# The last two steps of a pipelined compressed-interaction network written out in an order of their own

### Which function is being tuned?

```python
e = jnp.stack([tbl_0[ids[:, 0]], ..., tbl_38[ids[:, 38]]], axis=1)   # (1024, 39, 16)
x0 = xk = e
for idx, (W, b) in enumerate(params):                # W: (39, fields of xk, 128)
    z = jnp.einsum('bhd,bkd,hks->bsd', x0, xk, W) + b[None, :, None]
    z = jax.nn.relu(z)
    if idx != n_layers - 1:
        half = z.shape[1] // 2
        xk = z[:, :half, :]
        direct.append(z[:, half:, :])
    else:
        direct.append(z)
z = jnp.sum(jnp.concatenate(direct, axis=1), axis=-1)                 # (1024, 256)
h = jnp.concatenate([z, dense_ctx], axis=1)                           # 272 wide
h = jnp.maximum(h @ W_top1 + b_top1, 0.0)                             # 512
h = jnp.maximum(h @ W_top2 + b_top2, 0.0)                             # 256
y = h @ W_top3
```

### What does the change do?

The loop over steps now ends with step 31. Steps 32 and 33 are written out on TensorE, VectorE and ScalarE. In step 32 all of tile 31's layer 2 comes ahead of most of tile 30's layer 3, which is now finished inside the step. The spread copy of the last tile's layer 3 input goes to the idle buffer x1_spread. In step 33 the parts of top layer 1 that need no layer 3 result are put ahead of tile 31's layer 3, into z[0] and z[1]; the other part follows behind it. Top layer 2 goes into half_prod's banks, top layer 3 into z[0]; the relus are shared by ScalarE and VectorE.

```diff
             def spread_x2(t):
-                if t > 0:
+                last = t == TILES - 1
+                if last:
+                    sp.wait_ge(half_made[1, 4], HALVES * TILES)
+                elif t > 0:
                     sp.wait_ge(half_made[2, 2], HALVES * t)
...
+                dst = x1_spread if last else x2_spread
+                sp.dma_start(dst[:].rearrange("p j n -> p (j n)"), src).then_inc(x2_landed, 16)
...
+            def last_top1(b, ahead):
+                if ahead:
+                    pe.wait_ge(direct_summed, TILES)
+                    pe.wait_ge(dense_landed[b % 2], 16 * (b // 2 + 1))
+                    pe.wait_ge(left_z[0], TILES)
+                    pe.wait_ge(left_z[1], TILES)
+                else:
+                    pe.wait_ge(direct2_summed, TILES)
+                for m in range(TOP1 // P):
+                    ps = z[m // 2][:, m % 2 * TOP_N:(m % 2 + 1) * TOP_N]
+                    cols = slice(m * P, (m + 1) * P)
+                    if ahead:
+                        nc.tensor.matmul(ps, wt1_sb[:, 0, cols], pooled[:, b % 2, 0, :], start=(m % 2 == 0), stop=False)
+                        mm = nc.tensor.matmul(ps, wt1d_sb[:, cols], dense_sb[:, b % 2, :], start=False, stop=False)
+                    else:
+                        mm = nc.tensor.matmul(ps, wt1_sb[:, 1, cols], pooled[:, b % 2, 1, :], start=False,
+                                              stop=(m % 2 == 1))
+                        if m % 2 == 1:
+                            mm.then_inc(h1_done, 1)
+
+            def last_top2(b):
+                pe.wait_ge(half_lo_made[2, 2], HALVES * TILES)
+                for n, k in enumerate((0, 2, 1, 3)):
+                    if k < 2:
+                        pe.wait_ge(h1_ready, 4 * b + k + 1)
+                    else:
+                        pe.wait_ge(last_ready, k - 1)
+                    for m in range(TOP2 // P):
+                        mm = nc.tensor.matmul(half_prod[:, m, 0:TOP_N], wt2_sb[:, k, m * P:(m + 1) * P], h1[:, k, :],
+                                              start=(n == 0), stop=(n == TOP1 // P - 1))
+                        if n == TOP1 // P - 1:
+                            mm.then_inc(last_done, 1)
...
-            for s in range(TILES + 3):
+            for s in range(TILES):
...
+            s = TILES
+            high(s - 1, 2, 4)
+            half_high(s - 1, 2, 2, 1)
+            half_low(s - 1, 2, 2, 1)
+            high(s, 1, 0, start=True)
+            low(s - 1, 2, 4, stop=True)
+            half_high(s, 1, 1, 0)
+            whole(s, 1, 2)
...
+            half_high(s, 1, 4, 1)
+            half_low(s, 1, 4, 1, stop=True)
+            high(s, 2, 1)
+            whole(s, 2, 3)
...
+            low(s, 2, 4, stop=True)
+
+            s, last = TILES + 1, TOPS - 1
+            last_top1(last, True)
+            whole(s, 2, 0, start=True)
+            high(s, 2, 1)
+            high(s, 2, 4)
+            half_high(s, 2, 2, 0)
+            low(s, 2, 1)
+            half_low(s, 2, 2, 0)
+            whole(s, 2, 3)
+            half_high(s, 2, 2, 1)
+            low(s, 2, 4)
+            half_low(s, 2, 2, 1, stop=True)
+            last_top1(last, False)
+            last_top2(last)
+            last_top3(last)
...
+            s = TILES
+            half_product(s - 1, 2, 2, 1)
+            product(s, 1, 0)
+            half_lo_part(s - 1, 2, 2, 1)
+            half_product(s, 1, 1, 0)
...
+            product(s, 2, 1)
+            half_lo_part(s, 1, 4, 1)
+            product(s, 2, 3)
...
+            sum_direct(s - 1)
+            half_lo_part(s, 2, 2, 1)
+
+            s = TILES + 1
+            product(s, 2, 0)
+            product(s, 2, 1)
+            product(s, 2, 4)
+            half_product(s, 2, 2, 0)
+            product(s, 2, 3)
...
+            def relu(dst, src, col):
+                nc.vector.tensor_scalar(dst, src, bias_sb[:, col:col + 1], 0.0, ALU.add, ALU.max).then_inc(last_ready, 1)
...
+            hi_part(s, 2, 1)
+            take_slice(s, 2, 2)
+            leave(s, 1)
+            half_hi_part(s, 2, 2, 0)
```

### What does the profiler show before the change?

One profiled execution on the slowest core, in us unless ns is written; L12 is line 12 of the kernel. 1 busy time (PEld: TensorE's weight loads), 2 busy tenths in 40 slices (PEclk: granted clock), 3 DMA queues, 4 the chain that ended last, 5 costly groups with the idle time before them and its releaser, 6 DMA issues.

```text
span 1286.9 us, 12593 instructions
## 1 busy us (share of the span) xinstructions
PE 1214.3 (94%) x4080; PEld 773.3 (60%) x4080; DVE 1104.6 (86%) x740; ACT 735.1 (57%) x863; POOL 896.0 (70%) x452
## 2 busy tenths in 40 slices
PE   0489999999999999999999999999999999999978
PEld 0146666666666666666666666666666666666645
DVE  1279999999999689999999869999999959999870
ACT  1146666656566466656566456665666546666541
POOL 6558778777777568777877658787877748555541
PEclk9899999999999999999999999999999999999987
DMA  6677776677677657767677557767667737763310
GB/s 189 157 181 179 178 166 160 160 173 168 156 161 158 147 124 177 157 159 163 158 170 167 139 117 171 166 153 178 158 159 168 172 78 181 160 168 86 91 37 0
DMA packets 144760, 192.73 MB, mean 150 GB/s; under 512 B 74738, under 2 KB 80182, under 8 KB 136374
## 3 DMA queue, kind: packets, MB, share of 16 engines
q1 hardware_dynamic: 128078, 177.15, 58.2%
q10 hardware_dynamic: 6376, 12.14, 3.5%
q0 software_dynamic: 10240, 2.64, 2.3%
HBM read 179.55 MB, written 12.32 MB: 149 GB/s over the span
## 4 chain that ended last, share of the span: by engine, by line
PE 89%; DMA 4%; DVE 2%; issue 2%; ACT 1%; POOL 1%; SPq 1%; DVEq 0%; ACTq 0%
PE z L357 39%; PE z L369 9%; PE z L371 9%; PE z L381 9%; PE z L401 7%; PE z L390 7%; PE z L392 7%; DMA x_spread<-x_dram 2%; PE z L417 1%; PE z L427 1%; DVE prod L505 1%; PE z L419 1%; DMA x_rot<-x_dram 1%; POOL gathered L312 1%; DMA x_dram<-x 1%
## 5 line engine op out<-in xcount | busy, mean ns | idle before, releaser
L323 POOL TENSOR_TENSOR lo<-prod,hi 128x2048 fp32r<-128x2048 f32 x128 | 589.5, 4606 | 279.5 <-ACT hi L607 278.6
L357 PE MATMUL z<-prod,w_sb 128*128 128x512 f32 (+1 forms) x1216 | 554.9, 599 | 57.7 <-DVE prod L505 57.7
L505 DVE TENSOR_TENSOR prod<-x_slice,x_spread 128x2048 f32<-128x2048 f32 x224 | 511.0, 2281 | 15.2 <-DMA x_spread<-x_dram 12.3
L357 PEld LDWEIGHTS z<-prod,w_sb 128*128 128x128 f32 (+1 forms) x1216 | 233.3, 192 | 293.1 <-issue 279.3
L312 POOL DMA_INDIRECT gathered<-table,idx x320 | 306.3, 957 | 84.4 <-issue 74.3
L607 ACT CAST hi<-prod 128x2048 fp32r<-128x2048 f32 x128 | 243.7, 1904 | 160.7 <-DVE prod L505 158.5
L522 DVE TENSOR_TENSOR half_lo<-half_prod,half_hi 128x1024 fp32r<-128x1024 f32 x192 | 233.9, 1218 | 89.4 <-ACT half_hi L615 89.4
L615 ACT CAST half_hi<-half_prod 128x1024 fp32r<-128x1024 f32 x192 | 194.3, 1012 | 116.2 <-DVE half_prod L514 115.4
L514 DVE TENSOR_TENSOR half_prod<-x_slice,x_spread 128x1024 f32<-128x1024 f32 x192 | 235.1, 1225 | 1.3
L369 PE MATMUL z<-hi,w_lo 128*128 128x512 f32 x512 | 217.4, 425 | 8.0 <-ACT hi L607 8.0
L371 PE MATMUL z<-hi,w_hi 128*128 128x512 f32 x512 | 203.8, 398 | 0.0
(11 more groups left out here) (26 smaller groups left out, 353.2 us busy)
## 6 DMA issues: line engine op xcount, KB each, us to landing
x_spread<-x_dram SPq DMA_DIRECT2D x64, 1024.0 KB, 7.3
x_spread<-x_dram SPq DMA_DIRECT2D x160, 256.0 KB, 7.4
x_rot<-x_dram SPq DMA_DIRECT2D x96, 320.0 KB
x_rot<-x_dram SPq DMA_DIRECT2D x96, 240.0 KB
x_dram<-x ACTq DMA_DIRECT2D x64, 128.0 KB, 4.8
x_left<-x_dram SPq DMA_DIRECT2D x32, 240.0 KB
gathered<-table,idx POOLq DMA_INDIRECT x320, 4.7
x_dram<-gathered SPq DMA_DIRECT2D x32, 80.0 KB, 7.5
```

The lines of the kernel that those rows point to most:

```text
L323: nc.gpsimd.tensor_tensor(lo[:, slot], prod[:, PROD_SLOT[at]], hi[:, slot], ALU.subtract).then_inc(lo_made[layer, g], 1)
L357: mm = nc.tensor.matmul(z[layer][:], w, prod[0:rows, slot, k, :], start=(start and k == 0), stop=(stop and c == chunks[-1]))
L505: nc.vector.tensor_tensor(prod[0:ROWS0 if layer == 0 else P, slot, 0:len(chunks), :], left, right, ALU.mult).then_inc(made[layer, g], 1)
```

### What were the times without the change?

| what | value |
|---|---|
| median of 3 runs | 1285.81 us (1282.98 to 1288.01) |
| profiled execution: its own time, its span | 1288.68 us, 1286.9 us |
| TensorE matmul busy | 1214.3 us, 94% of the span |
| VectorE busy | 1104.6 us, 86% |
| ScalarE busy | 735.1 us, 57% |
| GpSimd busy | 896.0 us, 70% |
| chain that ended last | TensorE 89%, DMA 4%, VectorE 2%, issue 2% |

### Faster or slower?

New time over old: 0.9894, so faster.

The changed kernel takes 1271.85 us (median of 4 runs, 1270.24 to 1274.22) beside 1285.9 us of the kernel before: ratio 0.9894, 95% interval 0.9867 to 0.992. The profiled execution has a span of 1271.2 us, 15.7 us under the 1286.9 of before; some 0.3 us of that lie ahead of the change. (These are the two profiled executions; by the ratio of all runs the saving is 13.6 us.)

A forecast was written before the change was run, and what follows sets the result against it. TensorE (94% busy) bounds the kernel until the last tile, then chains of VectorE, ScalarE and a transfer. Saving 5.5 us by layer 3's end and 10.2 in the top block, 15.7 off 1286.9, gave 1270.5 us, range 1266 to 1277.

The forecast's parts named there:

- The prediction's reading: Small top layer 1 matmuls: four records of two took 2.07 us at the slow clock, some 1.1 at the fast one.
- The step on the order of the steps: Last tile's layer 3: z1 finished first, products from about 1235, layer 3 ending at 1256.4 against 1261.86, 5.5 us saved.
- The walk along VectorE's instructions: VectorE's new order at 2.2 us per product, 1.1 per half: last layer 2 remainder at about 1223.5, z1 left about 1225.5.
- The other terms: TensorE before the end of layer 3: 4.7 us for eight moved matmuls, 15.3 us for the last tile's layer 3.
- The step on the top block: After the last layer 3: 14.8 us left of 25.0, with eight of twelve layer 1 matmuls moved ahead; 10.2 us saved.
- The relu terms: Top block: two relu waits of 0.93 us go or are overlapped.
- The way to slower: Last layer 3: 4.7 us on the path, products still at 1244.7, low clock throughout, about 1290 us; chance of slower 0.01.

### Why was the prediction right in its total, and wrong in two of its terms?

Forecast were 1270.5 us, measured 1271.85. The forecast saving of 15.7 us was a sum of two: 5.5 us because the new order of steps ends the last layer 3 sooner, and 10.2 us in the last top block.

**The main cause.** The gain comes from eight of the last top block's twelve first-layer matmuls leaving the end of the kernel for a stretch ahead of the last layer 3, in which TensorE waited anyway in the old order of steps. With the new top block, its eight matmuls moved ahead, put alone into the old order of steps, the kernel took 1271.61 us beside 1270.63 for the full change and 1285.97 for the kernel before. With the same new block but all twelve matmuls left behind the last layer 3, it took 1282.02. So the move itself is worth 10.4 us, and the new form (relus on two engines, other banks) 4 us.

**Why moving 4.9 us of work saves about 10.** From the end of the last layer 3 to the end, the block with nothing moved took 20.3 us in its trace (new form of the block, old order of steps) and with the move 10.5. The eight matmuls are 4.9 us at the full clock (1240.23 to 1245.13 in the changed kernel). The other 4.9 are TensorE's clock. With the work left behind, the granted clock fell to 0.5 (1.2 GHz) 3.3 us after layer 3's end and stayed there for about 10 us, and a pair of records of a small matmul took 1.22 us instead of 0.70. In the four traces with the move (the changed kernel twice, the new top block in the old order twice) the clock was 1.00 from the last layer 3's end until TensorE's work was over; the two in the old order had it at 0.50 for some 3.4 us at that layer's start. The record of the timed runs agrees: the mean granted clock over a run was 0.984 or 0.985 in all twelve with nothing moved, and 0.988 to 0.993 in all eighteen with the move. The prediction's reading, that the time of the small matmuls depends on the clock, was right.

**What wasn't settled of the clock.** Why the move keeps it up is open. The fall came 3.3 us after the end of layer 3 in the kernel before, 3.3 us with only the block's new form, and about 8 us with the new order and the old top block. Ten useless matmuls in the gap of the kernel before gave one run in which it did not fall, with an old top block of 17.8 us instead of 25.0, but a median of only 1.9 us under the kernel before. So a filled gap does not by itself keep the clock. That the end of the kernel is now short does not explain it either, at least not alone: with the move TensorE works until 7.0 us after layer 3's end (the end of the second top layer), and no fall came at 3.3 us. Four of the eight moved matmuls use only 16 rows of the array, and in all three traces with a fall in the top block such matmuls stood just ahead of it; but they stood there too in the run with useless matmuls that kept the clock, and no run left them out. The Trainium skill, page "TensorE: Matmul & The Clock Gate", section "What's actually happening", states that the activity monitor runs free of the kernel's start, so that the point at which a kernel comes to the full clock moves from run to run, by 500 ns either way. No run here tests that for a fall: the 3.3, 3.3 and 8 us are one trace each of three different kernels, and the mean clock of 0.984 to 0.992 in the ten runs with useless matmuls says that the clock differed between runs of one kernel, but not where.

**The step on the order of the steps: right mechanism, but its 5.5 us were mostly not there.** The prediction had tile 30's layer 3 end at 1236.4, put 4.7 us of the top block behind it and 15.3 us of the last layer 3 behind that, and so came to 1256.4 for the end of layer 3 instead of 1261.86, through an earlier transfer. It ended at 1260.7, 0.9 us sooner when counted from a shared instruction. The transfer itself did come early: ScalarE left the activation at 1226.46 (forecast 1225.5, before 1231.98), and VectorE took up the last products at 1237.60 with no wait for it. One term was mis-sized: tile 30's layer 3 ended at 1240.4, 4.0 us later than forecast, and no longer the transfer but this end, and the moved block behind it, decided when the last layer 3 could start. The walk along VectorE's instructions had no term for its waits for ScalarE: 1.42 us and 1.67 us for slice copies and 0.56 us for a half cast, 3.65 us in all, until the product that feeds GpSimd's last 4.61 us subtraction started at 1230.15. The other terms held (4.9 us for the block, 15.6 for layer 3). So the last layer 3 started 47.7 us after the shared instruction, 0.7 us later than before, and ended sooner only because its first group ran at the full clock (3.70 us for 5.36).

**Why the two parts do not add up.** The order and the block use the same gap. With the new order and the old top block, nothing stood between tile 30's layer 3 and tile 31's, and the last layer 3 ended 4.4 us sooner than before; with the block put in between it ended 0.9 us sooner. On one chip the new order alone saved 7.8 us and the new top block alone 11.8; on another the top block alone saved 14.4 us and both together 14.7.

**The step on the top block: 14.8 us forecast, 10.5 measured.** It assumed the slow clock for part of the four remaining matmuls (3.2 us; they took 2.0, eight records at 1.00) and the old 6.6 us for the second top layer, which took 3.67 us. The relu terms held: 0.93 us waits gone or cut to 0.56. The low clock that it priced in did not come. The two errors, 4.3 us too early for the end of layer 3 and 4.3 us too long for what follows, cancelled, so that the total of 15.7 us met the 15.7 us between the profiled spans by luck. The measured saving over all runs is 13.6 us (ratio 0.9894), some 2 us less than in the one profiled pair.

**The way to slower did not occur.** It was put at about 1290 us and needed products still arriving at 1244.7 and a low clock all through layer 3; the products came at 1237.6 and the clock was 1.00.

### What carries over to other kernels?

When an engine idles in a wait that can't be shortened cheaply, look for work at the kernel's end whose inputs exist already. Moving it into the wait was worth more here (11.8 and 14.4 us on two chips) than shortening the wait (7.8 us). Do not add the two gains, since they use the same gap; try each alone, because the simpler one may be the whole of it. And give the work at the kernel's end two prices, one at each level of the clock: here the same old top block took 25.0 us in one trace and 17.8 in another, and which of the two a change will get was not foreseen.

### What did the runs show of the hardware that was not expected?

The clock can fall in the middle of back-to-back matmuls: in the kernel before it went to 0.5 at about 1265.1 with TensorE busy since 1263.40, after a wait of only 1.54 us and 17 us of work ahead of that at mostly full clock. Nor does a long wait have to come before a fall: with 6.1 to 6.7 us of TensorE idle ahead of layer 3 the layer's first eight matmuls took 5.4 us, but with a single idle of 1.14 us (1.36 in a second trace) behind the small top matmuls they took 5.37 us as well. In those two traces the clock was 1.00 when the layer began and fell about 0.6 us into it. With 1.47 us of idle behind ten full-height matmuls it stayed, and they took 3.67 us. Half of the small top matmuls use 16 rows of the array; whether that, or only the time at which the clock is granted, made this difference was not tried.

A kernel's profiled execution can also be its luckiest: with the useless matmuls it took 1277.32 us at a mean clock of 0.992, and the median of ten runs was 1283.0.
